# Spreading an RMS factor over TensorE: two 4-byte products with the identity against two rounded products with ones

## The edit

The two factors of each node column (`rms`, 128x2) are split by VectorE into a rounded part and its rest (two instructions on 128x2). One VectorE product of 128x512 lays the four columns on diagonals (`diag`, 128x4x128, fp32r). TensorE multiplies a 128x128 tile of ones by the rounded diagonals (256 columns) and adds the product by those of the rest (256 columns) in the same bank. `diag` shares the memory of the squares `sq`, so ScalarE's first square of a chunk waits for the product of the chunk before; in the last graph `diag` lies in `pt_hi`. GpSimd's first sum of a chunk waits for `sumsq` of the chunk before and no longer for its `bcast`. The tile epsilon times identity moves into `hs` and is made once for each graph by GpSimd, not once in all.

```diff
-        ones = sb("ones", [P, 1])
+        ones, ones_r = sb("ones", [P, 1]), sb("ones_r", [P, P], f32r)
...
-        sq_sum, sq = sb("sq_sum", [P, CH]), sb("sq", [P, 2, CH])
+        sq_sum = sb("sq_sum", [P, CH])
+        with ExitStack() as over:
+            sq = sb("sq", [P, 2, CH], scope=over)
+        diag = sb("diag", [P, 4, P], f32r)
...
-        rms_rows = sq_sum[:, :].rearrange("p (a b) -> p a b", b=P)
...
-        fixed = hs[:, :, 0:P]
-        msq, rms = sb("msq", [P, 2]), sb("rms", [P, 2])
+        fixed, eps_ident = hs[:, :, 0:P], hs[:, 0, P:2 * P]
+        rms_cols = sb("rms_cols", [P, 4])
+        msq, rms = rms_cols[:, 0:2], rms_cols[:, 2:4]
+        rms_split = sb("rms_split", [P, 4], f32r)
...
+        def diag_of(g):
+
+            if last_graph(g):
+                return pt_hi[:, 0, :].rearrange("p (a n) -> p a n", n=P)
+            return diag[:, :, :]
...  GpSimd, fsum
-                    if g == 0 and t == 0:
-                        pool.wait_ge(eps_ok, 2)
+                    if t == 0:
+                        nc.gpsimd.tensor_scalar(eps_ident, ident[:, :], epsilon_col[:, 0:1], None, ALU.mult).then_inc(eps_ok, 1)
+                        pool.wait_ge(eps_ok, 2 + g + 1)
...  GpSimd, first sum of a chunk
-                            pool.wait_ge(bcast_mm, upto(g, NC, c))
+                            pool.wait_ge(col_mm, upto(g, NC, c))
...  ScalarE, sq
+                    if p == 0 and (c == 0 and g > 0 or c > 0 and not last_graph(g)):
+                        act.wait_ge(bcast_mm, upto(g, NC, c))
...  VectorE, rms_rows
-                    for q in range(2):
-                        last = nc.vector.tensor_scalar(rms_rows[:, q, :], ident[:, :], 0.0, rms[:, q:q + 1], ALU.mult, ALU.add)
-                    last.then_inc(rms_rows_ok, 1)
+                    hi, lo = rms_split[:, 0:2], rms_split[:, 2:4]
+                    nc.vector.tensor_copy(hi, rms).then_inc(rms_hi_ok, 1)
+                    dve.wait_ge(rms_hi_ok, upto(g, NC, c + 1))
+                    nc.vector.tensor_tensor(lo, rms, f(hi), ALU.subtract).then_inc(rms_lo_ok, 1)
+                    dve.wait_ge(rms_lo_ok, upto(g, NC, c + 1))
+                    nc.vector.tensor_tensor(diag_of(g), ident[:, :].unsqueeze(1).broadcast_to([P, 4, P]),
+                                            f(rms_split[:, :]).unsqueeze(2).broadcast_to([P, 4, P]), ALU.mult).then_inc(rms_rows_ok, 1)
...  TensorE, bcast
-                    for q in range(2):
-
-                        last = nc.tensor.matmul(bank(hid_of(g, c)[1][1])[:, q * P:(q + 1) * P], rms_rows[:, q, :], ident[:, :], start=True, stop=True)
-                    last.then_inc(bcast_mm, 1)
+                    o = bank(hid_of(g, c)[1][1], CH)
+                    nc.tensor.matmul(o, ones_r[:, :], diag_of(g)[:, 0:2, :], start=True, stop=False)
+                    nc.tensor.matmul(o, ones_r[:, :], diag_of(g)[:, 2:4, :], start=False, stop=True).then_inc(bcast_mm, 1)
```

More of the change, by code:

```diff
@@ L68, in gnn_stack @@
         minus_half = sb("minus_half", [P, 8])
-        epsilon_col, eps_ident = sb("epsilon_col", [P, 1]), sb("eps_ident", [P, P])
+        epsilon_col = sb("epsilon_col", [P, 1])
         adj_hi, adj_lo = sb("adj_hi", [P, NT, N], f32r), sb("adj_lo", [P, NT, N], f32r)
@@ L190, in gnn_stack @@
         res_ok, stored = sem("res_ok"), [sem(f"stored{c}") for c in range(NC)]
-        eps_ok = sem("eps_ok")
+        eps_ok, rms_hi_ok, rms_lo_ok = sem("eps_ok"), sem("rms_hi_ok"), sem("rms_lo_ok")
         X_DMAS = 2
@@ L616, in do @@
                     pool.wait_ge(ident_in, 16)
-                    nc.gpsimd.tensor_scalar(eps_ident[:, :], ident[:, :], epsilon_col[:, 0:1], None, ALU.mult).then_inc(eps_ok, 1)
+                    nc.gpsimd.tensor_scalar(ones_r[:, :], ident[:, :], 0.0, 1.0, ALU.mult, ALU.add).then_inc(eps_ok, 1)
                     nc.gpsimd.tensor_tensor(b1w_col[:, :], b1_col[:, :], rmsw_col[:, :], ALU.mult).then_inc(eps_ok, 1)
@@ L661, in do @@
                         pool.wait_ge(fix_ok, upto(g, NT, t - 1))
-                    if g == 0 and t == 0:
-                        pool.wait_ge(eps_ok, 2)
+                    if t == 0:
+                        nc.gpsimd.tensor_scalar(eps_ident, ident[:, :], epsilon_col[:, 0:1], None, ALU.mult).then_inc(eps_ok, 1)
+                        pool.wait_ge(eps_ok, 2 + g + 1)
                     dh, dl = adj_hi[:, t, t * P:(t + 1) * P], adj_lo[:, t, t * P:(t + 1) * P]
-                    nc.gpsimd.tensor_tensor(fixed[:, t % 2, :], eps_ident[:, :], f(dl), ALU.add).then_inc(fsum_ok, 1)
+                    nc.gpsimd.tensor_tensor(fixed[:, t % 2, :], eps_ident, f(dl), ALU.add).then_inc(fsum_ok, 1)
                     pool.wait_ge(fsum_ok, upto(g, 2 * NT, 2 * t + 1))
@@ L696, in do @@
                         pool.wait_ge(rms_rows_ok, upto(g, NC, c))
-                    nc.gpsimd.tensor_tensor(rms[:, :], msq[:, :], minus_half[:, 0:2], ALU.pow).then_inc(rms_ok, 1)
+                    nc.gpsimd.tensor_tensor(rms, msq, minus_half[:, 0:2], ALU.pow).then_inc(rms_ok, 1)
             run("pool", do)
@@ L1068, in do @@
                         dve.wait_ge(rms_ok, upto(g, NC, c))
-                    nc.vector.tensor_scalar(msq[:, :], bank(hid_of(g, c)[1][0], 2), 1.0 / H, RMS_EPS, ALU.mult, ALU.add).then_inc(msq_ok, 1)
+                    nc.vector.tensor_scalar(msq, bank(hid_of(g, c)[1][0], 2), 1.0 / H, RMS_EPS, ALU.mult, ALU.add).then_inc(msq_ok, 1)
                 elif kind == "rms_rows":
```

## The computation

```python
def _rmsnorm(h, w, eps=RMS_EPS):
    var = jnp.mean(jnp.square(h), axis=-1, keepdims=True)
    return h * jax.lax.rsqrt(var + eps) * w
...
neighbor_sum = jnp.einsum('bnm,bmd->bnd', adjacency, x)
agg = epsilon * x + neighbor_sum
h = jnp.einsum('bnd,dh->bnh', agg, W1) + b1
h = jax.nn.silu(_rmsnorm(h, rms_weight))
out = jnp.einsum('bnh,hd->bnd', h, W2) + b2
```

## Baseline

| what | value |
|---|---|
| time, median of 3 | 2307.09 us (2306.78 to 2307.28) |
| profiled execution: its time / its span | 2309.39 / 2307.3 us |
| granted TensorE clock, mean | 0.995 |
| PE busy | 2236.8 us (97%) |
| DVE busy | 1708.2 us (74%) |
| ACT busy | 1358.1 us (59%) |
| POOL busy | 1055.6 us (46%) |
| share of PE in the chain that ended last | 87% |

### One profiled run, no edit

The page is one execution under the profiler, slowest core; times in us unless marked ns, Lnnn a source line. Parts: engine busy times, 40 slices in busy tenths (PEclk is TensorE's granted clock), DMA queues, the critical chain, the costliest instruction groups (busy, mean ns, idle before and its releaser), DMA issues.

```text
span 2307.3 us, 43017 instructions
## 1 busy us (share of the span) xinstructions
PE 2236.8 (97%) x14084; PEld 2001.9 (87%) x14084; DVE 1708.2 (74%) x3673; ACT 1358.1 (59%) x3122; POOL 1055.6 (46%) x1369
## 2 busy tenths in 40 slices
PE   6798999999999999999999999999999999999999
PEld 4587888989889898988989898898988989898898
DVE  5767677786867878687786868778686887868665
ACT  3436465565656556566665656656564665656456
POOL 2144454444445444444445445445444544454453
PEclk9899999999999999999999999999999999999999
DMA  7725143242423324242342424324252333424000
GB/s 169 180 71 100 47 95 83 71 92 59 98 61 79 83 71 93 58 99 67 74 92 61 92 60 97 78 68 91 58 100 61 84 82 73 92 59 95 24 15 19
DMA packets 622243, 181.76 MB, mean 79 GB/s; under 512 B 548607, under 2 KB 587495, under 8 KB 622023
## 3 DMA queue, kind: packets, MB, share of 16 engines
q1 hardware_dynamic: 620871, 177.90, 34.2%
q0 software_dynamic: 480, 1.07, 0.3%
q10 hardware_dynamic: 672, 0.05, 0.0%
HBM read 161.48 MB, written 17.43 MB: 78 GB/s over the span
## 4 chain that ended last, share of the span: by engine, by line
PE 87%; DVE 4%; issue 2%; DMA 2%; POOL 2%; SPq 1%; ACT 1%; ACTq 0%; DVEq 0%; POOLq 0%
PE ps L1103 28%; PE ps L1104 27%; PE ps L1105 27%; PE ps L1215 1%; DVE y L1004 1%; PE ps L1274 1%; PE ps L1266 1%; SPq L554 1%; POOL sq_sum L691 1%; DVE h_lo L1010 1%; PE ps L1171 1%; DVE blocks L957 1%; DMA v_b<-in_L_gnn_b 1%; DVE sq_sum L1074 0%; PE ps L1160 0%
## 5 line engine op out<-in xcount | busy, mean ns | idle before, releaser
L1103 PE MATMUL ps<-adj_hi,h_hi 128*128 128x512 f32 x1536 | 619.1, 403 | 32.3 <-DVE h_lo L1010 30.7
L1105 PE MATMUL ps<-adj_hi,h_lo 128*128 128x512 f32 x1536 | 607.1, 395 | 0.0
L1104 PE MATMUL ps<-adj_lo,h_hi 128*128 128x512 f32 x1536 | 607.0, 395 | 0.0
L691 POOL TENSOR_TENSOR sq_sum<-sq_sum,sq 128x256 f32<-128x256 f32 x384 | 323.6, 843 | 255.5 <-ACT sq L824 239.7
L1103 PEld LDWEIGHTS ps<-adj_hi,h_hi 128*128 128x128 f32 x1536 | 289.8, 189 | 85.7 <-DVE h_lo L1010 36.3
L1105 PEld LDWEIGHTS ps<-adj_hi,h_lo 128*128 128x128 f32 x1536 | 289.0, 188 | 70.4
L1104 PEld LDWEIGHTS ps<-adj_lo,h_hi 128*128 128x128 f32 x1536 | 289.8, 189 | 47.0
L824 ACT ACTIVATE sq<-ps,b_col 128x256 f32<-128x256 f32 x512 | 214.3, 471 | 154.6 <-PE ps L1105 57.3
L1103 PE MATMUL ps<-ac_hi,w_hi 128*128 128x256 f32 x1024 | 289.8, 283 | 4.8 <-DVE ac_lo L1063 4.2
L1103 PE MATMUL ps<-w_hi,act_hi 128*128 128x256 f32 x1024 | 291.3, 285 | 1.6 <-DVE tail L1094 1.6
L1105 PE MATMUL ps<-w_hi,act_lo 128*128 128x256 f32 x1024 | 288.9, 282 | 0.0
(11 more groups left out here) (135 smaller groups left out, 5137.5 us busy)
## 6 DMA issues: line engine op xcount, KB each, us to landing
plain<-in_adj SPq DMA_DIRECT2D x256, 256.0 KB, 2.7
blocks<-in_adj SPq DMA_DIRECT2D x1024, 64.0 KB, 2.3
out_x<-tail SPq DMA_DIRECT2D x64, 256.0 KB, 2.2
x_rows<-in_x SPq DMA_DIRECT2D x16, 512.0 KB, 3.9
x_rows<-in_x SPq DMA_DIRECT2D x16, 384.0 KB
v_w<-in_L_gnn_W SPq DMA_DIRECT2D x10, 512.0 KB, 5.8
stage<-in_L_gnn_W SPq DMA_DIRECT2D x2, 1024.0 KB, 6.2
x_rows<-in_x SPq DMA_DIRECT2D x16, 103.0 KB
```

The source lines that it names most:

```text
L691: nc.gpsimd.tensor_tensor(sq_sum[:, :], sq_sum[:, :], sq[:, q, :], ALU.add).then_inc(sum_ok, 1)
L1103: nc.tensor.matmul(o, w_hi, m_hi, start=start, stop=False, skip_group_check=skip)
L1104: nc.tensor.matmul(o, w_hi, m_lo, start=False, stop=False, skip_group_check=skip)
L1105: return nc.tensor.matmul(o, w_lo, m_hi, start=False, stop=stop, skip_group_check=skip)
```

## Measured

New time over old: 1.0046, so close to no change.

The changed kernel takes 2317.13 us (median of 5 runs, 2315.31 to 2319.71) where the kernel before takes 2306.78 us (median of 5): ratio 1.0046, 95% interval 1.0032 to 1.0061. It is slower by about 10 us. The profiled executions differ by less, 6.0 us (spans 2313.3 and 2307.3): that of the changed kernel was its fastest one (2315.31), that of the kernel before was slower than its median (2309.39). The granted clock is 0.995 in both.

A forecast was written before the change was run, and what follows sets the result against it. The prediction took TensorE to bound the kernel where the change acts (busy 139.1 of 140 us in two steady-state stretches). Its sum was 2307 - 13 (cheaper broadcasts) + 2 (later inputs) = 2296 us, between 2291 and 2303.

The forecast's parts named there:

- The cheaper products: TensorE: a float32 broadcast of 0.45 us becomes two rounded products of 0.24, saving 0.21 us a chunk, 13 over 64.
- The longer way to the broadcast: VectorE to TensorE: the broadcast's input comes 0.2 to 0.4 us later; most chunks have slack, so 2 us are charged.
- The length of the step: VectorE: two tiny instructions and one of 512 elements take 1.1 to 1.3 us a chunk with waits, against 0.95 before.
- What was called free: ScalarE's new wait costs nothing, as its SiLU steps already need the broadcast; GpSimd's sixteen extra small products fill idle time.
- The way to the other side: Orders laid out for the shorter chain: TensorE waits 0.3 us every chunk, 19 against 13 us, 2313 us; slower: chance 0.06.

## Afterwards

### Why the prediction was wrong

The prediction was 2296 us, in a range of 2291 to 2303, from 13 us saved on TensorE and 2 us lost to later inputs. The kernel took 2317.

**The main cause.** VectorE's step that prepares the broadcast became three instructions that depend on each other, and two small ones of them (128x2) take up to 0.7 us each while GpSimd works beside them. With these two left out the kernel took 2295.7 us, 13 below the kernel before on the same chip, in place of 10 above it; with VectorE's old two instructions put back under the new products it took 2300.5, 7 below. In the first chunks of twelve of the sixteen graphs the step went from 1.46 to 2.61 us, and TensorE lost about 0.7 us in each, because it waits there for a rounded rest of the next graph (`h_lo`) that VectorE makes after this step. In the first and the last two graphs the late broadcast itself cost TensorE 0.4 to 0.9 us in six chunks.

**The cheaper products: right in mechanism, too large in size.** A broadcast was said to fall from 0.45 to 0.24 us, in all 64 chunks, 13 us. Where the input is in time the trace has 0.23 us. The gain, measured with VectorE's old step, is 7 to 8 us (2300.45 against 2307.43, ratio 0.9964). In the first chunk of a middle graph the broadcast lies in front of a wait for `h_lo` that ends when VectorE is done, so a shorter broadcast only lengthens the wait, from 0.93 to 1.15 us. That takes out 12 of the 64 chunks, 2.6 us; the rest of what is missing was not traced to one place. The page before had the evidence: waits of 30.7 us for `h_lo` were its largest on TensorE, twelve of 0.93 us among them in these chunks.

**The longer way to the broadcast: this is the step that failed.** Its input was said to come 0.2 to 0.4 us later and to cost 2 us, because TensorE had waited only 0.7 us in all for that input. Two errors are in it. A short wait in sum says how often the input was late and nothing of how early it was otherwise: in the second chunk of a graph it came 0.4 us before the start of the product in front of the broadcast, the step grew by 0.67 us there (1.45 to 2.12), and the gain of that chunk was gone. And the consumer that was looked at was the wrong one: VectorE works in order, so what stands behind the step is delayed as well, and one of those results was already on the path that TensorE waits for. Measured, the longer step costs 17 to 19 us and not 2: with it the time is 1.0073 of the kernel before where the products are float32, and it goes from 0.9964 to 1.0046 where they are rounded.

**The length of the step.** The estimate of 1.1 to 1.3 us in every chunk rested on no row for instructions this small and left GpSimd out. It is what the step takes where GpSimd is idle (0.16 + 0.16 + 0.69 with short gaps, 1.09 us, in the third chunks); it takes 1.35 us in the fourth, 2.12 in the second and 2.61 in the first chunks, where GpSimd works beside it. The old pair showed the same in the profile before: 0.24 us at the least for one of its instructions, 0.52 in the mean, 1.46 for both in a first chunk and 0.48 in a third.

**What was called free.** ScalarE's new wait and GpSimd's extra instructions were said to cost nothing; of the shared memory nothing was said. All three together, with the old step and the old products, gave 0.9999 (0.9990 to 1.0009) of the kernel before.

**The way to the other side** was named, with a time of 2313 us from 0.3 us of waiting in every chunk, 19 us in all. As a sum that is near the 17 to 19 us measured, but by luck: the waiting is not in every chunk. In the middle graphs the first chunk loses 0.7 us net, the second gains nothing, the third and fourth gain their 0.21 us; the loss is larger at the end, where the last graph's chunks follow one another without other work between. In the last graph the broadcast waited up to 1.4 us for its diagonals.

That GpSimd is what stretches the step was tested by moving the GpSimd steps beside it in their order, with no work changed: the step in a first chunk went from 2.61 to 1.63 us, and 2317 became 2297.4 us. The instructions behind the step became shorter too. The kernel before went from 2308.8 to 2293.6 with the same order, so most of that time was lost before the change already, and the change made it larger.

### What to carry to other kernels

When an engine's step gets longer, look at what stands behind it in that engine's order, and not only at the one that reads its result: the cost falls on whichever result the bounding engine waits for. Slack is the distance from the input's end to the consumer's start, chunk by chunk; a small sum of waits does not show it. Count instructions on VectorE, and not elements, where GpSimd is at work beside it: three dependent ones of 128x2, 128x2 and 128x512 cost more than two of 128x128, and it may pay more to move GpSimd's steps (15 us in the kernel before) than to shorten TensorE's (7 to 8 us).

### What the runs showed of the hardware

A VectorE instruction on two columns took 0.16 us alone and 0.7 us beside GpSimd. In the changed kernel's trace, of the 64 casts of 128x2 the 44 that overlap a GpSimd instruction have a median of 0.70 us and the 20 others one of 0.17; the subtraction has 0.65 us (30) against 0.16 (34), the 128x512 product 1.19 (16) against 0.69 (48). Where a GpSimd instruction was already running at its start, the cast ended 0.02 to 0.03 us behind that instruction's end (43 of 44), the subtraction 0.02 us (28 of 29), the large product 0.55 us (15 of 16). A transpose of 128x512 just before them took 0.71 us beside GpSimd, 0.70 in the mean of all. So these instructions are held to the end of the other's and do not share a rate with it: the product of 512 elements loses 0.50 us, the cast of 2 elements 0.53. The Trainium skill, "SBUF — State Buffer", section "Who interferes with whom", says that VectorE and GpSimd share a port pair that is held for a whole instruction, that a VectorE instruction with two SBUF inputs contends with GpSimd's reads, and that a copy or cast can contend too, in a mode that uses both ports. This trace agrees, for a cast of 128x2 as well.

A float32 product costs more than its own records: in the kernel before, the 128x512 product behind a broadcast of four float32 records started 0.32 us before the next one, where 0.23 is usual; behind two rounded products it is 0.23. And a rounded product of 256 columns whose input ended TensorE's wait is followed by its neighbour after 0.22 us, not 0.12, so that a wait costs about 0.1 us beyond its own length. Why was not tested.
